# One mix step in every block of the main loop in place of two in three, and an earlier read of the finished rows' bank

## What was changed

`blocks_of_main` loops over two blocks with a mix step in each, 22 turns, in place of six blocks with four mix steps, 11 turns. Mix steps 3 to 46 so stand in blocks 52 to 95 (before: two of every three of blocks 52 to 117), 47 to 50 in blocks 96 to 99, and blocks 100 to 127 (before: 122 to 127) have none and are written out without a loop. `second_norm` is split: its statistics and the first of its two operations (shift and scale by the weights, which reads the bank) come ahead of the block's other VectorE work, and the second (which needs GpSimd's sum of x and bias) at the block's end. GpSimd makes that sum behind the block's first scatter, before behind its fourth. In the head, the matmul `bases` of a quad is issued ahead of the quad's last support tile instead of behind it, and VectorE copies a flag and the list of first rows behind its comparison of duplicates instead of ahead of it, so that TensorE's wait for them also moves.

```diff
--- before.py
+++ after.py
@@ -342,21 +342,15 @@
             step(h0, 1, mix=0, front=True)
             step(h0 + 1, 0, mix=1, front=True, mid=True)
             step(h0 + 1, 1, mix=2, front=True, mid=True, back=True)
-            turns = (NA - 5) // 4
+            turns = (NA - 4) // 2
             with eng.Fori(0, turns) as g:
                 if chain is not None:
-                    chain.enter(g, 4 * mixed)
-                m = 4 * g + 3
-                for r in range(6):
-                    h, k = 3 * g + h0 + 2 + r // 2, r % 2
-                    if r % 3 == 2:
-                        step(h, k)
-                    else:
-                        step(h, k, mix=m, front=True, mid=True, back=True)
-                        m = m + 1
+                    chain.enter(g, 2 * mixed)
+                for k in range(2):
+                    step(g + h0 + 2, k, mix=2 * g + 3 + k, front=True, mid=True, back=True)
             if chain is not None:
                 chain.leave(turns)
-            b, m = 2 * (h0 + 2) + 6 * turns, 4 * turns + 3
+            b, m = 2 * (h0 + 2) + 2 * turns, 2 * turns + 3
             while b < NSB:
                 if m < NA + 2:
                     step(b // 2, b % 2, mix=m, front=m < NA, mid=m <= NA, back=True)
@@ -706,7 +700,7 @@
 
                         pool.wait_ge(scat[1 - k], 16 * PC * (h + k))
                         pool.sem_inc(rows_left, 1)
-                    if c == 3 and back:
+                    if c == 0 and back:
                         pool.wait_ge(x_in, 32 * (mix - 1))
                         pool.sem_inc(passed, 1)
                         g.tensor_tensor(xb, xb, vec[:, LN2B:LN2B + 1, :].to_broadcast([P, 2, C]),
@@ -816,11 +810,9 @@
 
             pe.wait_ge(tab_read, TAB)
             pe.wait_ge(viol_ready, 1)
-            mm(ps[0:1, TRI, 0:1], tk[:, 0:1], onesf[:, 0:1], start=True, stop=True).then_inc(viol_mm, 1)
-            pe.wait_ge(flag_ready, 1)
+            mm(ps[0:1, TRI, POS:POS + 1], tk[:, 0:1], onesf[:, 0:1], start=True, stop=True).then_inc(viol_mm, 1)
             pe.wait_ge(first_ready, 1)
             mm(ps[:, TRI, 0:NSB], onesf[:, :], pball[:, :], start=True, stop=True).then_inc(first_mm, 1)
-            pe.wait_ge(first_ready, 2)
 
 
             def slot_bounds(start, stop):
@@ -884,12 +876,14 @@
                     heads(j + 1, 1 - par)
                 for k in range(QD):
                     slots(j, k)
+                    if k == QD - 1 and more:
+                        bases(j + 1)
                     tile(k)
-                if more:
-                    bases(j + 1)
 
             pe.wait_ge(w_in, 16 * 6)
             heads(0, 0)
+            pe.wait_ge(first_ready, 2)
+            pe.wait_ge(flag_ready, 1)
             bases(0)
             with pe.Fori(0, NG // 2) as i:
                 for s in range(2):
@@ -1430,10 +1424,6 @@
             v_link(v.tensor_scalar(qtab[:, :, 1], cols[:, 0:PC], float(P), None, ALU.mult))
             v_link(v.memset(buf[:, 0:1], 0.0))
             v_link(v.tensor_scalar(real[:, :], lane[:, :], float(NT), None, ALU.is_lt))
-            dve.wait_ge(viol_mm, 1)
-            v.tensor_copy(meta[0:1, 2:3], ps[0:1, TRI, 0:1]).then_inc(flag_ready, 1)
-            dve.wait_ge(first_mm, 1)
-            v.tensor_copy(firstb[:, :], ps[:, TRI, 0:NSB]).then_inc(first_ready, 1)
 
 
             def bucket_rows(j, par, k):
@@ -1522,6 +1512,9 @@
                 same = dupe[:, d:T, :]
                 v_link(v.tensor_tensor(same, bktA[:, d:T, :], bktA[:, 0:T - d, :], ALU.is_equal))
                 v_link(v.tensor_tensor(dupA[:, d:T, :], dupA[:, d:T, :], same, ALU.add))
+            dve.wait_ge(first_mm, 1)
+            v.tensor_copy(meta[0:1, 2:3], ps[0:1, TRI, POS:POS + 1]).then_inc(flag_ready, 1)
+            v.tensor_copy(firstb[:, :], ps[:, TRI, 0:NSB]).then_inc(first_ready, 1)
             quad_counts(0)
 
             quad_bases(0)
@@ -1719,17 +1712,19 @@
                 v.scalar_tensor_tensor(nb[:, FRONT:FRONT + 2], mvs[:, FRONT:FRONT + 2, 0], -1.0, rs[:, FRONT:FRONT + 2],
                                        ALU.mult, ALU.mult).then_inc(norm_ready, 1)
 
-            def second_norm(m):
+            def second_norm(m, part):
                 rows = [acc[:, ds(2 * C * m + C * u, C)] for u in range(2)]
+                if part == 1:
+                    dve.wait_ge(xb_ready, m + 1)
+                    for u in range(2):
+                        v.scalar_tensor_tensor(rows[u], rows[u], rs[:, BACK + u:BACK + u + 1], xb[:, u, :],
+                                               ALU.mult, ALU.add).then_inc(mix_done, 1)
+                    return
                 for u in range(2):
                     chain.inc(v.scalar_tensor_tensor(rows[u], rows_y(u), mvs[:, BACK + u, 0:1], vec[:, LN2G, :],
                                                      ALU.subtract, ALU.mult))
                 chain.wait()
                 v.sem_inc(y_left, 1)
-                dve.wait_ge(xb_ready, m + 1)
-                for u in range(2):
-                    v.scalar_tensor_tensor(rows[u], rows[u], rs[:, BACK + u:BACK + u + 1], xb[:, u, :],
-                                           ALU.mult, ALU.add).then_inc(mix_done, 1)
 
             MIXED = 3 + 4 + 4 + NEWTON + 2
 
@@ -1739,6 +1734,9 @@
                 left = NSB if not static else NSB - i
                 dve.wait_ge(exp_mm, EXP0 + PC * i)
                 rows_one_hot(k, 8, S).then_inc(ohtB_ready, 1)
+                if back:
+                    second_stats(mix - 2)
+                    second_norm(mix - 2, 0)
                 if left > 2:
                     dve.wait_ge(meta_out, i + 1)
                     dve.wait_ge(ds_out, i + 1)
@@ -1748,14 +1746,10 @@
                     pair_runs(i + 1)
                 if front:
                     attention(mix)
-                if back:
-                    second_stats(mix - 2)
                 if front or back:
                     norm_factors(FRONT if front else BACK, 2 * (front + back))
                 if front:
                     first_factors(mix)
-                if back:
-                    second_norm(mix - 2)
                 if left > 3:
                     dve.wait_ge(perm_mm, i + 3)
                     prepare(i + 3)
@@ -1770,6 +1764,8 @@
                 if left > 1:
                     dve.wait_ge(rows_left, i + 2)
                     places(i + 1, 1 - k)
+                if back:
+                    second_norm(mix - 2, 1)
                 if last_att:
                     kv_blocks()
```

## The computation

```python
def gnn(x, weight, adj_val, edge_row, edge_col):
    support = jnp.matmul(x, weight)
    msgs = adj_val[:, None] * support[edge_col]
    return jax.ops.segment_sum(msgs, edge_row, num_segments=x.shape[0])

def mix(x, Wqkv, ...):
    q, k, v = jnp.split(jnp.einsum('nfc,oc->nfo', x, Wqkv), 3, axis=-1)   # then 8 heads of 32
    q, k = jax.nn.elu(q) + 1.0, jax.nn.elu(k) + 1.0
    kv = jnp.einsum('nshd,nshm->nhmd', k, v)
    z = 1.0 / (jnp.einsum('nlhd,nhd->nlh', q, jnp.sum(k, axis=1)) + EPS_ATTN)
    t = jnp.einsum('nlhd,nhmd,nlh->nlhm', q, kv, z)
    x1 = layer_norm(t + x, ln1_g, ln1_b)
    h = jax.nn.gelu(jnp.einsum('nfc,oc->nfo', x1, W1) + b1, approximate=False)
    y = jnp.einsum('nfc,oc->nfo', h, W2) + b2
    return layer_norm(y + x1, ln2_g, ln2_b)

xn = _layernorm(x)
x = x + gnn(xn, weight, edge_weight, src, dst) + mix(xn[None], ...)[0]
x = x + ffn(_layernorm(x)[None], ...)[0]      # the half of the rows with the highest weights
```

## The kernel as it stood

| | |
|---|---|
| time, median of 3 runs | 3981.62 us (3978.73 to 4013.63) |
| the profiled execution | 3998.32 us, its span 3996.5 us |
| granted TensorE clock, mean | 0.882 of full |
| busy in the span | PE 3136.4 us (78%), DVE 2660.8 (67%), POOL 2155.1 (54%), ACT 1492.7 (37%) |
| GpSimd's scatters of the main stage (L702) | 896, 978.6 us busy |
| `expand` and the second-pass projections (L953) | 731.1 us busy on PE |

### Profiler output for the unedited kernel

How to read it: one execution, slowest core, us unless ns; L and a number is a source line. 1 busy time by engine, 2 the same in 40 slices (tenths; PEclk the granted TensorE clock), 3 DMA queues, 4 the chain that set the end, 5 groups by cost and what they waited for, 6 DMA issues and landing times. The chain is left out here.

```text
span 3996.5 us, 81549 instructions
## 1 busy us (share of the span) xinstructions
PE 3136.4 (78%) x18722; PEld 2370.3 (59%) x18722; DVE 2660.8 (67%) x6670; ACT 1492.7 (37%) x3571; POOL 2155.1 (54%) x2352
## 2 busy tenths in 40 slices
PE   3777739999988787787788877999999990008998
PEld 2444427777766666666666655777777760007886
DVE  5878885555556766666666756999999998540111
ACT  4444406666653343333333432333333324002222
POOL 1444526676754555455445566777777770272222
PEclk7889869999987988878888888999999995559999
DMA  4677718898985665556555657888888880251111
GB/s 146 235 255 255 255 56 295 299 307 299 306 276 173 215 196 190 182 181 195 188 185 191 203 205 246 277 277 278 276 276 276 277 264 0 69 177 62 54 52 43
DMA packets 423817, 818.33 MB, mean 205 GB/s; under 512 B 46443, under 2 KB 197991, under 8 KB 423592
## 3 DMA queue, kind: packets, MB, share of 16 engines
q1 hardware_dynamic: 342408, 553.46, 45.5%
q0 software_dynamic: 81184, 262.84, 17.4%
HBM read 459.96 MB, written 356.17 MB: 204 GB/s over the span
## 5 line engine op out<-in xcount | busy, mean ns | idle before, releaser
L702 POOL DMA_INDIRECT sorted_rows<-rowbuf,posu x896 | 978.6, 1092 | 855.3 <-ACT rowbuf L1259 604.9
L1087 PE MATMUL ps<-rowbuf,mainbuf 128*128 128x256 f32 x3584 | 844.8, 392 | 31.8 <-DVE mainbuf L1797 26.4
L1797 DVE TENSOR_SCALAR mainbuf<-cols,rowbuf 128x128 f32<-128x128 f32 x1792 | 816.3, 525 | 64.8 <-DMA rowbuf<-sorted_rows 54.6
L735 POOL TENSOR_TENSOR acc<-acc,node 128x256 f32 x896 | 673.6, 752 | 196.3 <-POOL acc L735 144.7
L1087 PEld LDWEIGHTS ps<-rowbuf,mainbuf 128*128 128x128 f32 x3584 | 621.6, 189 | 254.9 <-DVE mainbuf L1797 180.5
L1259 ACT ACTIVATE rowbuf<-ps 128x512 f32<-128x512 f32 x896 | 526.0, 595 | 628.4 <-PE ps L953 611.1
L953 PE MATMUL ps<-mainbuf 128*128 128x256 bf16 x5376 | 731.1, 284 | 27.5 <-ACT rowbuf L1259 18.7
L953 PEld LDWEIGHTS ps<-mainbuf 128*128 128x128 bf16 x5376 | 520.6, 102 | 163.7 <-issue 46.9
L1339 ACT ACTIVATE node<-ps 128x512 f32<-128x512 f32 x448 | 267.5, 597 | 609.2 <-PE ps L1087 512.8
L1009 PE MATMUL ps<-wqkvT,node 128*128 128x256 f32 x392 | 156.3, 538 | 164.0 <-DVEq L1728 163.9
L1643 DVE TENSOR_SCALAR mainbuf<-mainbuf,lane 128x1024 bf16<-128x1024 bf16 (+1 forms) x256 | 116.6, 455 | 249.1 <-PE ps L953 194.8
(11 more groups left out here) (318 smaller groups left out, 4499.6 us busy)
## 6 DMA issues: line engine op xcount, KB each, us to landing
rowbuf<-sorted_rows SPq DMA_DIRECT2D x448, 516.0 KB, 4.5
mainbuf<-slot_rows_in_window SPq DMA_DIRECT2D x128, 448.0 KB
acc<-bucket_rows SPq DMA_DIRECT2D x128, 416.0 KB, 6.1
sorted_rows<-node SPq DMA_DIRECT2D x105, 258.0 KB, 2.2
mainbuf<-support_rows SPq DMA_DIRECT2D x128, 192.0 KB
sorted_rows<-rowbuf,posu POOLq DMA_INDIRECT x994, 3.4
node<-in_x SPq DMA_DIRECT2D x104, 128.0 KB, 5.1
xn_transposed<-rowbuf SPq DMA_DIRECT2D x14, 896.0 KB, 7.5
```

What stands on the lines that cost most here:

```text
L702: g.indirect_dma_start(pairs_d, bass.IndirectOffsetOnAxis(posu[:, PC * k + c:PC * k + c + 1], 0), rowbuf[:, S * k + 2 * c:S * k + 2 * c + ...
L735: g.tensor_tensor(acc[:, ds(at, C)], acc[:, ds(at, C)], sums[:, k, h * C:(h + 1) * C], ALU.add).then_inc(acc_done, 1)
L1087: last = mm(ps[:, GRP + k, h * C:(h + 1) * C], ohw[:, k % 2, s * P:(s + 1) * P], rowbuf[:, BT * k + s, 0:C], start=t == 0, stop=t == 1)
L1797: v.tensor_scalar(ohw[:, k % 2, s * P:(s + 1) * P], cols[:, :], rowbuf[:, r, C + 1:C + 2], rowbuf[:, r, C:C + 1], ALU.is_equal, ALU.mult). ...
```

## Forecast, written ahead of the run

No engine was full; DVE's chain would bound mix blocks and GpSimd's scatters plain ones. 48 x 16.2 + 28 x 9.8 = 1052 us against about 1170, plus the head's savings, made 171 us less: 3810 us, range 3740 to 3890.

## Timing with the edit

Change in run time: -4.9%.

The changed kernel takes 3808.38 us (median of 10 runs, 3802.29 to 3814.28) against 4010.56 us (median of 10) for the kernel before, run beside it: ratio 0.951, 95% interval 0.9485 to 0.9534. Its profiled execution has a span of 3796.6 us against 3996.5.

A forecast was written before the change was run, and what follows sets the result against it.

The forecast's parts named there:

- The wait for the bank goes: Mix stage: PE's 158.6 us bank wait and DVE's 85.5 us sum wait mostly go; blocks 52 to 127 save 118 us.
- VectorE's chain sets a mix block: Blocks with a mix step: DVE's own work of some 13.2 us sets each, estimated at 16.2 us, 48 of them.
- GpSimd sets a plain block: Blocks without a mix step: seven back-to-back scatters make 9 us, taken as 9.8 us for each of 28.
- The head gives 53 us: Head: DVE's 18.0 us flag wait goes, and about 35 us of the waits on the bases' matmul come back.
- The sum: Whole kernel: 118 us less in blocks 52 to 127 plus the head's part, together about 171 us less, near 3810 us.
- The rival: Main stage: mix block 19.5 us, plain 11, so 74 us more, head gives 20 back: about 4035 us; chance of slower 0.04.

## Looking back

### Why the prediction was right, and where its terms were off

The main cause of the 202 us gained is the early read of the MLP's bank. Before, VectorE released the bank only behind its attention and norm work, 9.0 to 12.5 us into a mix block (a block with a mix step), and TensorE stood before `mlp_down`; in the changed kernel it is free after 2.5 us. With the read alone put back into mid-block the changed kernel took 4067 us instead of 3808, and TensorE's wait for the bank was back at 180.7 us (47 times). The new schedule did not help: with the old one put back, mix steps in two of three blocks, and all else new, the kernel took 3729 us, 79 us less still; and with the new schedule and head, but the old norm and the old place of GpSimd's sum, it took 4091 us, slower than the kernel before by 2.1%.

- **The wait for the bank goes: right, and under-priced.** The prediction took TensorE's 158.6 us for the bank and VectorE's 85.5 us for GpSimd's sum as what mostly goes, and made 118 us of it for the blocks 52 to 127. The early read alone is worth 259 us, and much of that is the clock. With the bank read in mid-block TensorE idles in each mix block, its granted clock in the stage is 0.78, and 4990 matmuls take 800 us; with the early read the clock is 1.00 throughout, TensorE's longest wait there is 3.0 us, and 4953 matmuls take 622 us. Four matmuls of `mlp_down` took 2.04 us right behind an idle stretch of 4.54 us, and four of the same shape 1.13 us a little later. So the lower level, 1.2 GHz, accounts for the 178 us more of busy time, and the idle time itself comes beside it (187 against 90 us in the two windows). The Trainium skill names in TensorE: Matmul & The Clock Gate, Part 1, two states of the clock, 1.2 GHz when idle and 2.4 GHz when busy. The durations of the two groups of four matmuls fit that, at 1.8 to 1.
- **VectorE's chain sets a mix block: right, its size was off.** The forecast was 13.2 us of work and, with waits and a clock not always full, 16.2 us. It is 638 / 48 = 13.3 us busy and 14.84 us in all, and the difference is 48 x 1.36 = 65 us of the sum. The allowance was too large: the clock is 1.00 in the whole stage. (The old loop's 66 blocks, which the forecast read as 1035 us and 15.7 us each, ran from 1239 to 2292 us, 16.0 us each; the window of 1035 us holds between 64 and 65 of them.)
- **GpSimd sets a plain block (one without a mix step): right, its size was off the other way.** The forecast was 9.8 us, the measurement is 10.7; 28 x 0.9 = 25 us. Two memsets of 0.91 us each more on GpSimd in 26 of these blocks, 47 us in all, made the kernel 52 us slower. The 28 plain blocks have the scatters of a full stage, and no mix work runs beside them. This is what the schedule costs. In the kernel with two mix blocks in three, a plain block is only 6.4 us, or 9 to 12 us at the loop's end, as GpSimd catches up during the mix blocks; VectorE then waits 5.9 us for it in the whole loop of 66 blocks, against 154.5 us in the 28 plain blocks of the changed kernel. The Trainium skill's Perfetto Trace Analysis, section DMA Instruction — SWDGE (GPSIMD), says that such an instruction's recorded end is the last descriptor generated, not the data moved. That fits the rows here: back-to-back scatters start every 1.28 us, at 0.97 us recorded each, while they land some 3.4 us behind their issue.
- **The head gives 53 us: wrong.** With the head put back the kernel took 3812 us, 3 us more with intervals that overlap; by the traces it is 12 us at most. The flag's wait of 18.0 us did go and the head's first scan starts 13.6 us earlier. The 35 us from the bases' matmul did not come: that wait is 35.1 us up to 400 us, where it was 38.3, and 41.7 us over the whole head, where it was 52.1 (the forecast had it grow to about twice 38.3). In one place of the trace the moved matmul still comes behind the third support tile, before which TensorE has stood 2.0 us for ScalarE. TensorE's waits for ScalarE at the support tiles are no longer than before (25.9 against 29.8 us), so why the wait stayed is open.
- **The sum came out close partly by luck.** 118 us were forecast for blocks 52 to 127 and 53 for the head. From block 52's start to that of block 127 it is 1167 us before and 1001 us after, 166 us less; 29 us were gained ahead of that, some 20 up to the main stage's first block and 10 in block 51, the first with a second norm. So the stage gave 48 us more than forecast and what lies ahead of it 24 us less. And the 171 us were taken from a time before of 3981.62 us (median of 3), while the median of 10 is 4010.56: the gain was under-forecast by 31 us and the base was 29 us low, which is why 3810 and 3808 agree so well.
- **The rival** (28 scatter-bound blocks and a shorter loop cost more than the waits give) was right in that the schedule costs time: without the early read the kernel is slower than before, at 4091 us. It is not what happened, as a mix block takes 14.84 us and not the 19.5 it needed. The prediction didn't ask what each of the two parts gives alone, and so missed that one of them costs time.
- **GpSimd's sum** behind the first scatter instead of the fourth is worth 33 us (3841 us with it behind the fourth), though the trace of the changed kernel shows it ready 3.9 us or more early in every mix block, and the three scatters of 1.28 us between make 3.8. The slack of one trace did not tell what happens when it is used up: with the sum moved back VectorE stood for it in 10 blocks, all behind 1410 us, 27.4 us in all.

### To carry to other kernels

When two engines hand a buffer to and fro, look at how far into its work the reader releases it, and move the read to the front even if the rest of the reader's work stays: here 2.5 us into a block instead of 8 to 12.6 us was worth 259 us, the larger part of it TensorE's clock. Work for a busy engine was better spread over the blocks that are bound by another engine; packed together, it left a tail bound by the other engine alone (79 us here). When a change has two parts, price each without the other.

### What the runs showed of the hardware beyond expectation

In nearly every turn of its loop VectorE loses time that no wait explains. In the changed kernel one operation of 0.16 us takes 1.7 to 2.0 us in 21 of the 22 turns of two blocks, with no wait recorded, and that is the difference between 14.0 and 16.0 us a block:

```profile
1637.59 0.16 DVE L1373 SCALAR_TENSOR_TENSOR rs<-newt,rs 128x4 f32<-128x4 f32 x1
1637.79 1.87 DVE L1371 SCALAR_TENSOR_TENSOR newt<-rs 128x4 f32<-128x4 f32 x1
```

Two of the mix blocks written out behind the loop have such an operation too (1.82 us each), so it does not hang on the loop alone. In the kernel before, with six blocks to a turn, VectorE also had 42.3 us of idle time in 9 stretches of up to 4.9 us that no recorded wait ended. With the early read and that loop, the plain block at the end of a turn takes 9 to 12 us where the other takes 6.4. The shorter loop has no such idle stretches. What causes either is open; no run tested it.
